# Paced sends of routed rows, and a token encoder that keeps its weights stationary

**Trace summary.** One profiled execution on the slowest core, in us unless ns is written; L12 is line 12 of the kernel. 1 busy time (PEld: TensorE's weight loads), 2 busy tenths in 40 slices (PEclk: granted clock), 3 DMA queues, 4 the chain that ended last, 5 costly groups with the idle time before them and its releaser, 6 DMA issues.

```text
span 417.4 us, 9170 instructions
## 1 busy us (share of the span) xinstructions
PE 335.2 (80%) x2646; PEld 274.5 (66%) x2646; DVE 259.0 (62%) x836; ACT 209.2 (50%) x480; POOL 203.5 (49%) x156
## 2 busy tenths in 40 slices
PE   1789999878749658266439988999999999999980
PEld 1667668655527446145228877888888888888870
DVE  5953656688735855467055675776666666666750
ACT  1554884868645555144014544555555555555540
POOL 5023810004735636717754554456656556555662
PEclk9999986999875976759558999999999999999996
DMA  6999398962631336426446997668776877664442
GB/s 145 304 352 378 121 418 340 384 206 95 237 117 68 137 113 152 167 53 128 150 77 80 152 142 116 93 98 116 103 105 93 110 105 104 97 87 55 48 52 33
DMA packets 82224, 61.86 MB, mean 148 GB/s; under 512 B 55799, under 2 KB 75800, under 8 KB 80736
## 3 DMA queue, kind: packets, MB, share of 16 engines
q1 hardware_dynamic: 68418, 42.65, 37.8%
q0 software_dynamic: 13760, 18.63, 25.8%
HBM read 15.76 MB, written 35.27 MB: 122 GB/s over the span
## 4 chain that ended last, share of the span: by engine, by line
PE 63%; DVE 11%; issue 9%; ACT 6%; another core or an unknown queue 5%; DMA 3%; POOL 1%; SPq 0%; ACTq 0%; DVEq 0%; POOLq 0%
PE bank L1679 23%; PE bank L1666 21%; PE bank L1560 2%; PE bank L1562 2%; PE bank L1420 2%; PE bank L1381 2%; PE bank L1411 2%; PE bank L1546 2%; PE bank L1513 1%; DMA reg_w<-b 1%; POOL out L590 1%; ACT reg_p L693 1%; DVE reg_a L844 1%; ACT reg_a L667 1%
## 5 line engine op out<-in xcount | busy, mean ns | idle before, releaser
L590 POOL DMA_INDIRECT out<-reg_h,meta x74 | 116.5, 1575 | 84.5 <-DMA out<-reg_h,meta 30.9
L1666 PE MATMUL bank<-reg_z,w1s 128*128 128x256 f16 (+1 forms) x936 | 115.7, 273 | 23.1 <-issue 20.9
L1679 PE MATMUL bank<-w2s,reg_h 128*128 x888 | 112.5, 278 | 2.4 <-DVE reg_h L1316 2.3
L1666 PEld LDWEIGHTS bank<-reg_z,w1s 128*128 x936 | 89.5, 100 | 37.6 <-issue 25.8
L569 POOL DMA_INDIRECT slot_rows<-reg_z,slots x64 | 64.3, 1005 | 90.9 <-DVE slots L1136 60.6
L1679 PEld LDWEIGHTS bank<-w2s,reg_h 128*128 128x128 f16 x888 | 87.9, 100 | 15.3 <-issue 3.6
L784 ACT ACTIVATE reg_a<-bank,b1s 128x256 f32<-128x256 f32 (+1 forms) x156 | 70.7, 463 | 54.2 <-PE bank L1666 27.3
L796 ACT ACTIVATE reg_h<-bank,meta 128x256 f32<-128x256 f32 x74 | 35.1, 474 | 74.6 <-PE bank L1679 47.5
L1322 DVE SCALAR_TENSOR_TENSOR reg_h<-reg_w,meta,reg_h 128x256 f32<-128x256 f32 x74 | 35.9, 485 | 53.7 <-ACT reg_h L796 43.0
L1316 DVE SCALAR_TENSOR_TENSOR reg_h<-reg_a,reg_h 128x256 f16<-128x256 f32 (+1 forms) x156 | 64.6, 414 | 5.4
L1314 DVE TENSOR_SCALAR reg_h<-reg_a 128x256 f16<-128x256 f32 (+1 forms) x156 | 45.7, 293 | 26.0 <-issue 15.8
(11 more groups left out here) (228 smaller groups left out, 363.2 us busy)
## 6 DMA issues: line engine op xcount, KB each, us to landing
slot_rows<-reg_z SPq DMA_DIRECT2D x8, 1360.0 KB, 9.8
reg_h<-w SPq DMA_DIRECT2D x12, 512.0 KB, 9.3
out<-reg_p SPq DMA_DIRECT2D x8, 512.0 KB
reg_w<-w SPq DMA_DIRECT2D x4, 512.0 KB, 10.6
out<-reg_z SPq DMA_DIRECT2D x1, 1280.0 KB, 15.1
out<-reg_h,meta POOLq DMA_INDIRECT x74
reg_a<-inv_rows SPq DMA_DIRECT2D x6, 193.5 KB
reg_a<-masks SPq DMA_DIRECT2D x1, 1056.0 KB, 11.0
```

The lines of the kernel that those rows point to most:

```text
L590: nc.gpsimd.indirect_dma_start(out=out.rearrange("t p c -> (t p) c"), out_offset=bass.IndirectOffsetOnAxis(ap=meta[:, p, s, 0:1], axis=0), ...
L1666: last = mm(bank[(0, 2, 3)[n % 3]][:, 0:rows_of(p)], w1s[:, wp, bass.ds(expert[p], 1), kt, j * P:(j + 1) * P].rearrange("p e c -> p (e c)" ...
L1679: last = mm(bank[4 + n % 4][:, 0:H], hT[:, p % 2, hp, f, s * P:(s + 1) * P], w2s[:, wp, bass.ds(expert[p], 1), f, :].rearrange("p e c -> p ...
```

**Old kernel.**

| | us |
|---|---|
| median of 3 runs (lowest to highest) | 422.32 (418.06 to 427.49) |
| profiled execution, own time | 419.19 |
| its span | 417.4 |
| busy: PE, DVE, ACT, POOL | 335.2, 259.0, 209.2, 203.5 |

**Reference program.**

```python
word_embeds = emb_table[input_ids]                        # 179 columns
mag, T = _stft_mag(sig, window)                           # 33 frames x 33 frequencies x 64 symbols
up = _linear_interp_last(feat, L)                         # frames to tokens
stft_enc = transpose(up) @ proj_w.T + proj_b              # 77 columns
h = concatenate([word_embeds, stft_enc], axis=-1)
h = h + attention(layernorm(h))                           # window of 5 keys
...
# experts: capacity 1280 rows each
buf = zeros((E * cap + 1, d)).at[slot].set(xf[st])
hid = gelu(einsum('ecd,edf->ecf', buf, w1) + b1)
eo = einsum('ecf,efd->ecd', hid, w2) + b2
out = zeros_like(xf).at[st].add(eo_flat[slot] * w)
```

**Change tried.** A send of tile k waits until the send of tile k-1 to the same side has landed, and the two sides of a tile now follow one another, so at most two sends are in flight. The encoder makes `[77, 66]` with the weights as the stationary operand, ScalarE adds the bias, and PE turns the result by a product with the identity into the frame-major form that `ta` needs; VectorE copies it. VectorE's third weight half (`pair_low(2)`) moves behind the attention table, and the encoder's bias becomes a column.

```diff
-            sp.dma_start(pbs[V:V + FR, :], proj_b.partition_broadcast(FR)).then_inc(ld_pw, 16)
+            sp.dma_start(pb_col, proj_b.rearrange("(p o) -> p o", o=1)).then_inc(ld_pw, 16)
...
-            def send_rows(c, side):
+            def send_rows(c):
                 pool.wait_ge(slots_ready, c + 1)
-                for n in chunk_tiles(c):
+                for k, n in enumerate(chunk_tiles(c)):
                     pool.wait_ge(x_lo, n + 1)
-                    nc.gpsimd.indirect_dma_start(
-                        out=slot_rows,
-                        out_offset=bass.IndirectOffsetOnAxis(ap=slots[:, side, n:n + 1], axis=0),
-                        in_=x2w[:, n % RING, :], in_offset=None).then_inc((sent_low, sent_high)[side][c], 16)
+                    for side in range(2):
+                        sent = (sent_low, sent_high)[side][c]
+                        wait(pool, sent, 16 * k)
+                        nc.gpsimd.indirect_dma_start(
+                            out=slot_rows,
+                            out_offset=bass.IndirectOffsetOnAxis(ap=slots[:, side, n:n + 1], axis=0),
+                            in_=x2w[:, n % RING, :], in_offset=None).then_inc(sent, 16)
             for c in range(len(CHUNKS)):
-                send_rows(c, 0)
-                send_rows(c, 1)
+                send_rows(c)
...
-            for n in range(6):
+            for n in range(2):
+                pair_high(n)
+            act.wait_ge(enc_done, 1)
+            act.wait_ge(ld_pw, 32)
+            nc.scalar.activation(projT, bank[1][0:DS, 0:B * FR], ACT.Identity, bias=pb_col).then_inc(enc_biased, 1)
+            for n in range(2, 6):
                 pair_high(n)
...
-            for n in range(3):
+            for n in range(2):
                 pair_low(n)
...
-            dve.wait_ge(enc_done, 1)
-            then(nc.vector.tensor_tensor(ta[V:V + FR, :, DE:H],
-                                         bank[1][V:V + FR, 0:B * DS].rearrange("p (b d) -> p b d", b=B),
-                                         pbs[V:V + FR, :].unsqueeze(1).to_broadcast([FR, B, DS]),
-                                         ALU.add), t_chain)
+            dve.wait_ge(enc_turned, 1)
+            then(nc.vector.tensor_copy(ta[V:V + FR, :, DE:H],
+                                       bank[2][V:V + FR, 0:B * DS].rearrange("p (b d) -> p b d", b=B)), t_chain)
...
+            pair_low(2)
             dve.wait_ge(ld_zc, 32)
...
+            for j in range(NFP):
+                kk = P if j < NFP - 1 else V
+                last = mm(bank[1][0:DS, 0:B * FR], pw[0:kk, j, :], mag[0:kk, :, j],
+                          start=(j == 0), stop=(j == NFP - 1))
+            last.then_inc(enc_done, 1)
+            pe.wait_ge(enc_biased, 1)
+            pe.wait_ge(ld_con, 16)
             for b in range(B):
-                for j in range(NFP):
-                    kk = P if j < NFP - 1 else V
-                    last = mm(bank[1][V:V + FR, b * DS:(b + 1) * DS], mag[0:kk, b * FR:(b + 1) * FR, j],
-                              pw[0:kk, j, :], start=(j == 0), stop=(j == NFP - 1))
-            last.then_inc(enc_done, 1)
+                last = mm(bank[2][V:V + FR, b * DS:(b + 1) * DS], projT[:, b * FR:(b + 1) * FR], ident[0:DS, 0:DS],
+                          start=True, stop=True)
+            last.then_inc(enc_turned, 1)
```

More of the change, by code:

```diff
@@ L234, in build @@
         kT = carve(reg_a, 4 * TPG * KEYS + 2 * WIN + GRP + 2 * TPG * KEYS, P, [2, B, KZ])
+        projT = carve(reg_a, 4 * TPG * KEYS + 2 * WIN + 2 * B * KZ, DS, [B * FR])
         cut = 0
@@ L273, in build @@
         bv_s = carve(reg_h, 8192, 1, [H])
-        pbs = carve(reg_h, 8192, P, [DS])
+        pb_col = carve(reg_h, 8448, DS, [1])
         epsr = sb("epsr", [P, 1])
@@ L304, in build @@
             "dft_done", "sq_done", "m2_done", "root_done", "mag_done"))
+        enc_biased, enc_turned = sem("enc_biased"), sem("enc_turned")
         enc_done, t_zero, t_chain, ta_centred = sem("enc_done"), sem("t_zero"), sem("t_chain"), sem("ta_centred")
@@ L878, in pair_low @@
                                                ALU.mult, ALU.subtract).then_inc(stage_free_v, 1)
-            for n in range(3):
+            for n in range(2):
                 pair_low(n)
-            dve.wait_ge(ld_pw, 32)
             dve.wait_ge(ld_emb, 32)
             dve.wait_ge(t_zero, 4)
-            dve.wait_ge(enc_done, 1)
-            then(nc.vector.tensor_tensor(ta[V:V + FR, :, DE:H],
-                                         bank[1][V:V + FR, 0:B * DS].rearrange("p (b d) -> p b d", b=B),
-                                         pbs[V:V + FR, :].unsqueeze(1).to_broadcast([FR, B, DS]),
-                                         ALU.add), t_chain)
+            dve.wait_ge(enc_turned, 1)
+            then(nc.vector.tensor_copy(ta[V:V + FR, :, DE:H],
+                                       bank[2][V:V + FR, 0:B * DS].rearrange("p (b d) -> p b d", b=B)), t_chain)
             def centre(tab_ap, src, m, chain_sem, done):
```

**Effect.** Run time went down by 4.2%.

| | before | after |
|---|---|---|
| median of 10 runs (lowest to highest), us | 421.79 (417.19 to 427.49) | 404.67 (399.97 to 409.21) |
| ratio, 95% interval | | 0.9576 (0.9522 to 0.963) |
| span of the profiled execution, us | 417.4 | 405.3 |
| first send starts, us | 98.5 | 100.0 |
| last send starts, us | 207.9 | 213.4 |

The kernel became faster by 4.2%. Each ratio here compares only executions within 1.5% of the fastest of their kernel (fast runs), and the profiled execution of the kernel after, which took 407.09 us, is not one of them. The profiled executions differ by 12.1 us. At the first send the kernel after is 1.5 us behind, so in these two traces the whole gain, 13.6 us, arises behind it.

The account below looks back on a forecast made before the run. Two bounds were named: the encoder on PE at the front, and the stretch of sends with its unexplained standstills. The sum was 422.3 - 2.7 (encoder) - 10.6 (sends, net of pace) = 409 us, range 396 to 424.

Parts of the forecast that it names:

- the stops are instruction fetches or unit loads held up behind the rows in flight: During the send bursts: all engines' unexplained standstills, 21.7 us in three pieces, read as fetches or loads delayed by sends.
- allowing two in flight should shorten them: Sends, 98 to 217 us: limiting indirect sends in flight to two shortens the standstills, by 12 to 15 us.
- 12 to 15 us off the stops, 4 us back for pace: Stretch of the sends: shorter standstills gain 12 to 15 us, slower sends (about 1.7 us each) cost 4; 10.6 us net.
- the encoder gives 2.7 us and most of it stays: Front of the kernel: 34 matmul instructions (3.8 us) replace 68 (7.53 us), one weight half moves; some 2.7 us, mostly kept.

**Why the prediction was right on the time and wrong on the mechanism.**

The prediction was 409 us in a range of 396 to 424; the change took 404.67 us, a ratio of 0.9576 (0.9522 to 0.963).

**The main cause: PE's increments no longer came late.** While GpSimd issues indirect sends one after another, 0.96 us each with 0.30 us between, increments of semaphores by PE's finished matmuls arrive late, up to about 11 us, and many of them come only when the burst pauses or ends. ScalarE, which waits for them, stood still for 35.3 us in the kernel before and for 6.1 us after; VectorE and PE stood still behind it. From the first send to the end of attention PE needed 67 us before and 53 us after. The landing wait of the change puts some 0.8 to 1 us without an issue between pairs of sends, and with that the increments arrive. The test is the kernel with no landing wait but a memset of 0.54 us after each pair: it took 395.3 us beside 419.8, a ratio of 0.937, and ScalarE waited 5.0 us for late releases. With the new order of the sides and neither wait nor pause the ratio was 1.003. With the same memsets gathered after every eighth send it was 0.962, and four of the five late releases left there ended within such a pause; with three sends in flight it was 0.972: the fewer or rarer the pauses, the less is gained. The sum of ScalarE's waits does not measure the time, though: with three in flight it was still 32.5 us.

What holds the increments back while GpSimd issues was not found, and the profiler's own part in it stays open. Every execution timed here ran under the profiler, and its own record thins out in the same kernels: of the sends' 1,024 landing marks, 16 a send, the list of increments holds 168 in the kernel before, 548 in the kernel after and 411 in the one with a memset after each pair. Whether the increments would be as late without the profiler, no run shows.

**Where the gain shows on PE.** From 262 us before and from 250 us after, the two traces run alike (155.4 and 155.3 us). Between the first send and that point PE ran the same 758 matmuls in 163.5 us before and in 150.0 us after. Its idle time fell by only 3 us, from 50.9 to 47.8, since 23.9 us of waits for rows took the place of the late releases; its busy time fell by 10.5 us, from 112.7 to 102.2, at a higher granted clock (0.77 until unit 0 and 0.79 behind it before, 0.82 and 0.89 after). The prediction had no term for this. Whether the clock rose because the stops were gone was not tested. With the memset it is the idle time that falls: from the first send to the end it was 42.1 us in place of 63.1, the busy time 252.7 us in place of 255.8.

**Step "the stops are instruction fetches or unit loads held up behind the rows in flight": wrong.** Instructions do travel by DMA: the Trainium skill's page "Runtime: NRT & Kernel Launch", section "Instruction fetch mechanics", has them come in blocks of 16 KiB, and the profile of the kernel before agrees with 25 packets and 0.41 MB on one of its instruction queues, while the other has 21 packets of at most 8 KiB. But the longest stop lasted from 168.4 to 179.8 us, the only two instruction packets in it had moved by 171.3 us, from then to 179.7 us the DMA engines were idle in more than half of the slices, and what ended the stop was an increment of PE recorded at 179.65 us. The chain of waits of the kernel before pointed there: it called its piece of 8.71 us a release by "another core or an unknown queue", on a kernel of one core, and with that it named an increment whose maker it could not place.

**Step "allowing two in flight should shorten them": right in effect, by another way.** It was not the bound but the pause that the bound brings. In steady sending a send lands 2.44 us after its issue began while the next is issued 1.27 us after it, so about two were in flight before the change too, and only in a few places did three or four pile up. Through most of the longest stop no backlog stood behind it.

**Step "12 to 15 us off the stops, 4 us back for pace": right as a net sum by luck, and both terms too small.** The sum took 10.6 us, near the upper end of the 8 to 11 that its two terms give; the traces show 13.6 us behind the first send, of which 10.5 are shorter busy time of PE. The three pieces of the chain that the forecast named, 6.70, 8.71 and 6.32 us, are gone. The pace was forecast as about 1.7 us a send; steady pairs take 3.24 us, 1.62 a send, and with longer waits the 64 sends took 113.4 us, 1.8 each (27 to 30 us a chunk). The price was larger than 4 us: PE waited 11.8 us for the rows of unit 0 and 12.1 us for those of unit 7, both held by sends that ended later, where the forecast had named these loads and not sized them. PE began unit 0 only 1.5 us earlier than before (165.06 in place of 166.58 us), although attention had ended 12 us earlier. The kernel with the memset needs 24 to 26 us a chunk; its PE waited 4.4 us for rows, and that it is faster than the change goes with this.

**Step "the encoder gives 2.7 us and most of it stays": too large, and not kept in the profiled execution.** The matmuls took 4.89 us in place of the 3.8 forecast, since an instruction takes 0.144 us and not 0.11, and bias and turn took 1.1 us, as forecast. So the table was ready 1.55 us earlier than before, and not 2.7. Two things behind it took that back: the ten fillers took 4.13 us in place of 2.26, and the weight half that now stands ahead of the first products took 1.29 us of the chain. In another trace of the change the fillers took 2.26 us and the first product with the table began 2.0 us earlier than before, so the gain is there in some executions and eaten in others. The times cannot tell 2.7 us from nothing: the encoder alone took 418.3 us beside 419.8, a ratio of 0.995 (0.987 to 1.002), and on one chip the whole change took 407.1 us and the change of the sends alone 406.1 us. On the fillers, the clock shown as granted was 1.00 (2.4 GHz) in both traces, yet one filler began every 0.41 us in the one and every 0.23 us in the other, after the same wait of 0.4 us of PE for the bias.

**The size differed on another chip.** There the same change gave a ratio of 0.988 (0.980 to 0.995): 407.1 us beside 410.9. The kernel with the change is nearly as fast on both; it is the kernel before that varies. A delay that differs from chip to chip would fit, but no trace of the kernel before was taken on that chip, and this stays open.

**What to carry to other kernels.**

If an engine stands still while its releaser's work is long done, look for what another engine is doing unbroken at that time: here a dense run of indirect DMAs on GpSimd, where a pause of 0.5 us after every second issue was worth 6% on the one chip where it ran. In these runs a pause of known length after every pair was better than a landing wait, which costs the round trip on top, and better than a long pause after eight. As long as it is open whether the delay is there without the profiler, time such a change without it too. A shorter matmul phase is worth nothing if fillers or a moved piece of work behind it take up the time, so follow the chain down to the next product before counting it.

**What the runs showed of the hardware that was not expected.**

- Increments of PE's matmuls arrived up to about 11 us late during unbroken indirect sends; those of ScalarE and GpSimd were recorded within 0.02 us of the end of their instruction in the same stretches, and VectorE's at most 1.9 us late.
- DMA engines were idle for more than half of the last 8 us of a burst of sends, where little else moved: the transfers of one send occupied them for about 0.5 us of its 1.27 us. There the limit is GpSimd's issue, not the transfer.
- With the front of the kernel unchanged, the first send began at 94.5 us in one profiled execution and at 98.6 in another; the granted clock of PE from 60 to 94 us was 1.00 in the first and 0.86 in the second. So 4 us between two single profiles can arise ahead of the change, beside a different clock.
